# One row pair a slot, y ahead of the turn, and the last output tile in slot 3 of a state-space stage

### What is the reference?

```python
proj = einsum('bsd,od->bso', rmsnorm(x) * norm_w, in_proj_w)      # gate, hid, B, C, dt
hBC = silu(causal_conv(proj[..., DIN:DIN + CONV_DIM], conv_w, conv_b))
L = exp(segsum(A * dt))                                          # exp(acs[i] - acs[j])
M = einsum('bcihn,bcjhn->bcijh', C, B) * L                       # within a chunk
y = M @ (hid * dt) + (earlier chunk's state through C, exp(acs)) + Dp * hid
yg = y * silu(gate)
yg = yg * rsqrt(mean(yg * yg over each group) + EPS) * gnorm_w
out = einsum('bsd,od->bso', yg, out_proj_w)
return x + out
```

### Which lines change?

Four things move. On TensorE the y products of tile s-2 come ahead of the turn of tile s-1, and the output products of tile 7 go from slot 2 to slot 3. On VectorE the four sums into x_acc go from the end of slot 2 to slot 3, ahead of `to_tokens`, and the row pairs are subtracted one a slot from slot 4 to slot 2 (before, slot 7 did two). On ScalarE the magnitudes follow one a slot, pair 4 now in slot 0, and the exponentials of pairs 0 to 3 stand in slot 0 ahead of the tap of C and of the silu of B (before, behind both). On the DMA queue a tile's refill comes ahead of the weight refill. The loop's body starts at slot 4.

```diff
-ABS_AT = {5: (0,), 6: (1,), 7: (2,), 8: (3, 4), 1: (5,), 2: (6,), 3: (7,)}
-ODD_AT = {4: (0,), 5: (1,), 6: (2,), 7: (3, 4), 0: (5,), 1: (6,), 2: (7,)}
-EXP_AT = {0: (0, 1, 2, 3), 4: (4, 5, 6, 7)}
+CUT = 4
+ODD_AT = {4: 0, 5: 1, 6: 2, 7: 3, 8: 4, 0: 5, 1: 6, 2: 7}
+ABS_AT = {5: 0, 6: 1, 7: 2, 8: 3, 0: 4, 1: 5, 2: 6, 3: 7}
...
             def slot(at, last=False):
                 s, g = at.s, at.g
+                if at.tile(3):
+                    refill_tile(*at.tile(3), last)
                 if s + 4 < PAIRS:
                     refill_w(g, s + 4)
...
-                if at.tile(3):
-                    refill_tile(*at.tile(3), last)
...
                 if at.new and s == 0:
+                    if not early_rows:
+                        exps(g, 0)
+                        exps(g, 1)
                     tap_c(g)
                 elif one:
                     silu_gate(*one)
                 if at.new and not (last and 2 * s + 4 >= HV):
                     split_hi(g, 2 * s + 4)
                 if at.new and s == 0:
+                    if not early_rows:
+                        exps(g, 2)
+                        exps(g, 3)
                     silu_bc(g, 0)
                 elif one:
                     silu_hid(*one)
                 if three:
                     square(*three)
-                if at.new:
-                    for u in ABS_AT.get(s, ()):
-                        if s < 4:
-                            magnitudes(g, u)
-                        elif not last:
-                            magnitudes(g + 1, u)
-                    if not early_rows:
-                        for u in EXP_AT.get(s, ()):
-                            exps(g, u)
+                if at.new and s == 4:
+                    for u in range(4, U):
+                        exps(g, u)
+                if at.new and s in ABS_AT and not early_rows:
+                    if s < CUT:
+                        magnitudes(g, ABS_AT[s])
+                    elif not last:
+                        magnitudes(g + 1, ABS_AT[s])
...
                 if three:
                     low_wo(*three)
+                if s == 3 and at.before is not None:
+                    add_out(at.before)
                 if one:
                     to_tokens(*one)
-                if s == 2 and at.before is not None:
-                    add_out(at.before)
-                if at.new:
-                    for u in ODD_AT.get(s, ()):
-                        if s < 4:
-                            odd_dif(g, u)
-                        elif not last:
-                            odd_dif(g + 1, u)
+                if at.new and s in ODD_AT:
+                    if s < CUT:
+                        odd_dif(g, ODD_AT[s])
+                    elif not last:
+                        odd_dif(g + 1, ODD_AT[s])
...
                 if at.new:
                     project(g, 2 * s + 1)
-                if at.tile(4):
+                if s == 3 and at.before is not None:
+                    out_proj(at.before, U - 1)
+                elif s != 2 and at.tile(4):
                     out_proj(*at.tile(4))
+                if at.tile(2):
+                    within(*at.tile(2))
                 if at.tile(1):
                     transposes(*at.tile(1), at.before)
                 if at.new and s == 1:
                     pair_products(g, at.before)
-                if at.tile(2):
-                    within(*at.tile(2))
```

More of the change, by code:

```diff
@@ L341, in slot @@
                                             ).then_inc(rstd_ready, 1)
-            for s in range(3):
+            for s in range(CUT):
                 slot(Slot(s, 0))
             with pool.Fori(0, GROUPS - 1) as g:
-                for s in range(3, SLOTS):
+                for s in range(CUT, SLOTS):
                     slot(Slot(s, g))
-                for s in range(3):
+                for s in range(CUT):
                     slot(Slot(s, g + 1, g))
-            for s in range(3, SLOTS):
+            for s in range(CUT, SLOTS):
                 slot(Slot(s, GROUPS - 1))
-            for s in range(3):
+            for s in range(CUT):
                 slot(Slot(s, GROUPS, GROUPS - 1, False))
@@ L505, in _ @@
             slot(Slot(2, 0))
+            slot(Slot(3, 0))
             with act.Fori(0, GROUPS - 1) as g:
-                for s in range(3, SLOTS):
+                for s in range(CUT, SLOTS):
                     slot(Slot(s, g))
-                for s in range(3):
+                for s in range(CUT):
                     slot(Slot(s, g + 1, g))
-            for s in range(3, SLOTS):
+            for s in range(CUT, SLOTS):
                 slot(Slot(s, GROUPS - 1), last=True)
-            for s in range(3):
+            for s in range(CUT):
                 slot(Slot(s, GROUPS, GROUPS - 1, False))
```

### What did one profiled run look like?

How to read it: one execution, slowest core, us unless ns; L and a number is a source line. 1 busy time by engine, 2 the same in 40 slices (tenths; PEclk the granted TensorE clock), 3 DMA queues, 4 the chain that set the end, 5 groups by cost and what they waited for, 6 DMA issues and landing times. The chain is left out here.

```text
span 1192.1 us, 18771 instructions
## 1 busy us (share of the span) xinstructions
PE 1035.8 (87%) x5842; PEld 734.3 (62%) x5842; DVE 838.4 (70%) x1232; ACT 644.7 (54%) x1118; POOL 399.3 (33%) x322
## 2 busy tenths in 40 slices
PE   3469998998999898899899989889878798887996
PEld 1357777877877777787787778778652233234442
DVE  4758878878887887888788787787555687623323
ACT  1387575765756757576675766746301366630200
POOL 0005534543543544454455354445600000000000
PEclk9679999999999999999999989999978699997998
DMA  4514342443353344244244424362003611000000
GB/s 146 195 49 138 120 157 91 150 150 102 134 159 123 126 129 146 83 167 149 85 144 145 146 106 150 122 213 89 10 32 116 278 41 40 20 1 0 1 1 35
DMA packets 45456, 127.70 MB, mean 107 GB/s; under 512 B 7280, under 2 KB 13040, under 8 KB 44528
## 3 DMA queue, kind: packets, MB, share of 16 engines
q1 hardware_dynamic: 45424, 127.29, 31.9%
HBM read 123.46 MB, written 3.80 MB: 107 GB/s over the span
## 5 line engine op out<-in xcount | busy, mean ns | idle before, releaser
L789 PE MATMUL proj_ps<-h_hi,w_hi 128*128 128x512 f32 x576 | 237.0, 411 | 8.0 <-DVE w_lo L580 4.5
L590 DVE SCALAR_TENSOR_TENSOR conv_acc<-proj_ps,conv_w,conv_acc 128x510 f32<-128x510 f32 (+2 forms) x240 | 178.8, 745 | 78.1 <-ACT conv_acc L396 57.4
L789 PE MATMUL proj_ps<-h_lo,w_hi 128*128 128x512 f32 x576 | 227.6, 395 | 0.0
L789 PE MATMUL proj_ps<-h_hi,w_lo 128*128 128x512 f32 x576 | 227.1, 394 | 0.0
L396 ACT ACTIVATE conv_acc<-proj_ps,conv_b,conv_w 128x512 f32<-128x512 f32 x80 | 62.2, 777 | 209.6 <-PE proj_ps L789 209.6
L311 POOL TENSOR_TENSOR y_tmp<-y_tmp,gate 128x512 f32<-128x512 f32 x64 | 104.3, 1630 | 206.8 <-DVE y_tmp L629 206.8
L304 POOL TENSOR_TENSOR off_mat<-off_mat,cb_off 128x512 f32<-128x512 f32 x64 | 93.8, 1466 | 140.7 <-DVE cb_off L655 102.1
L622 DVE TENSOR_TENSOR m_mat<-m_mat,cb 128x512 f32<-128x512 f32 x128 | 136.2, 1104 | 0.3
L789 PEld LDWEIGHTS proj_ps<-h_hi,w_hi 128*128 128x128 f32 x576 | 110.0, 191 | 41.0 <-issue 19.4
L580 DVE TENSOR_TENSOR w_lo<-w_raw,w_hi 128x512 fp32r<-128x512 f32 x144 | 113.3, 807 | 19.1 <-ACT w_hi L390 18.9
L789 PEld LDWEIGHTS proj_ps<-h_hi,w_lo 128*128 128x128 f32 x576 | 109.7, 190 | 24.6
(11 more groups left out here) (233 smaller groups left out, 1698.7 us busy)
## 6 DMA issues: line engine op xcount, KB each, us to landing
w_raw<-in_w_main SPq DMA_DIRECT2D x72, 512.0 KB, 3.3
m_mat<-acs_rows SPq DMA_DIRECT2D x64, 512.0 KB, 5.5
wo_raw<-in_w_out SPq DMA_DIRECT2D x32, 512.0 KB, 4.5
off_mat<-exp_acs SPq DMA_DIRECT2D x64, 256.0 KB, 4.6
w<-in_w SPq DMA_DIRECT2D x2, 3072.0 KB, 16.2
q_st<-q_parts_d SPq DMA_DIRECT2D x48, 64.0 KB, 2.3
early_space<-in_ctxT SPq DMA_DIRECT2D x1, 2048.0 KB, 9.2
k_st<-k_parts_d SPq DMA_DIRECT2D x48, 32.0 KB, 1.8
```

The costliest lines, as they stand in the source:

```text
L590: ins = nc.vector.scalar_tensor_tensor(acc[:, :, k:], src[:, :, :SEQ - k], conv_w[:, col, KC - 1 - k], acc[:, :, k:], ALU.mult, ALU.add)
L789: ins = nc.tensor.matmul(ps[:], w[:, n % WR, k, :], h[:, k, :], start=k == 0 and i == 0, stop=k == KD - 1 and i == 2)
```

### How long did it take before?

| what | value |
|---|---|
| median of 3 runs (1194.15 to 1198.35) | 1197.61 us |
| the profiled execution: time / span | 1193.87 us / 1192.1 us |
| granted TensorE clock of it, mean share | 0.938 |
| PE, DVE, ACT, POOL busy over the span | 87%, 70%, 54%, 33% |
| 200 to 300 us: PE, DVE, ACT, POOL busy in 100 us | 93.25, 82.84, 66.76, 48.76 us |
| clock granted, 200 to 300 us | 0.98 |
| from hid of a slot 8 to that of the next group (149.52 to 250.34 us) | 100.8 us |
| y products of one tile (436.66 to 438.20 us) | 1.5 us |
| load of a row pair, median from issue to landing | 5.5 us |

### What happened to the run time?

The kernel now needs 4.4% less time.

The kernel after takes 1142.41 us (median of 4 runs, 1140.48 to 1145.38) against 1195.88 us of the kernel before in the same comparison: ratio 0.9558, 95% interval 0.9522 to 0.9595. The profiled execution took 1142.42 us, its span fell from 1192.1 to 1140.6 us. That is 53 us less; 24 us had been forecast.

The account below looks back on a forecast made before the run. TensorE was taken to bound the state-space stage, idle mainly at the turn's waits for hid. Terms -3.0 - 2.2 - 0.2 + 1.7 + 0.3 gave -3.4 us a group, times seven about -24 us: likeliest 1174 us, range 1163 to 1189.

Parts of the forecast that it names:

- TensorE sets the pace, and its waits are the turn's waits for hid: State-space stage's eight groups: TensorE busy 93 of each 100 us, nearly all idle time the turn awaiting hid, 48.4 us.
- the price of a wait: TensorE's turn waits in the state-space stage: removing them counted as -3.0 and -2.2 us a group, nothing for the clock.
- The row load causes slot 8's wait, -3.0 us: VectorE's 2.94 us row-load wait in slot 7; one pair a slot, subtracted later, loaded ahead of weights: -3.0 us a group.
- Spreading the pairs puts 1.7 us more into slot 1: Slot 1: ScalarE filled from slot 0, no y products as filling, so the 0.95 us wait grows by about 1.7 us.
- 0.9 us are left of slot 3's wait: Slot 3's 3.13 us wait: sums moved to slot 3, y products ahead of the turn, 0.9 us left, -2.2 us.
- The y products fill the small waits: TensorE's small waits in other slots vanish with y products ahead of the turn as filling: -0.2 us a group.
- The way to slower, exponentials ahead of the tap of C: Slots 1 and 4: C's convolution delayed, fourth half projection waits, sums hold VectorE; +1.1 us a group, 1205 us; slower 0.05.

### Why the direction was right and the size too small

The main cause of the 53 us: each pass from group to group lost two waits of TensorE, for the turn (the transposes of a tile) waiting for hid, 2.6 us on the mean in slot 8 and 3.1 us in slot 3, and with them the stretches at half clock behind such waits. A pass fell from 100.14 to 93.37 us: 4.2 us of it waiting, 2.6 us the same matmuls run faster. The forecast had 3.4 us a pass, all of it waiting.

- "TensorE sets the pace, and its waits are the turn's waits for hid": right. They fell from 6.9 to 2.7 us a pass, and the stage shrank with them.
- The step that failed is the price of a wait. The forecast took 3.0 us of waiting as 3.0 us of time and put the clock behind it at nothing, without a reason; it gave back 2.6 us a pass, about 18 of the 29 us by which the forecast fell short. In the trace of before, matmuls behind such a wait start 0.43 us apart instead of 0.23 for some microseconds, which cost 1.6 us after a wait of 3.04 us. The trace had shown it: y products of 1.07 us where slots without such a wait have 0.61. That this is the clock and not other work is shown by filling the two waits of the kernel before with matmuls of no use: the cause of the waits was left as it was, 22 matmuls a pass came on top, and a pass fell from 100.14 to 97.86 us at a granted clock of 1.00, the kernel by 1.4%. The Trainium skill, page "TensorE: Matmul & The Clock Gate", Part 1, has the clock stepping between 1.2 and 2.4 GHz with how busy the engine has lately been; the two start distances, 0.43 against 0.23 us, a factor of 1.9, agree roughly with these levels.
- "The row load causes slot 8's wait, -3.0 us": right in cause, and the wait is gone; the 3.0 us were those of one pass, the longest of seven, whose mean was 2.6 us. But the forecast named three edits as one cause. Only the order of the load was needed: on the kernel before, a tile's refill put ahead of the weight refill and nothing else ended the wait and gave 1168.6 us against 1189.0 us, for the load had stood 9.4 us behind the weights' wait.
- "Spreading the pairs puts 1.7 us more into slot 1": about right. With the load order and the spreading on the kernel before, slot 1's wait went from 0.95 to 2.64 us and the kernel took 1183.3 us, worse than with the load order alone. In the kernel after, the wait is 2.4 us (1.4 us more) and the clock drops behind it in two of the six passes. With two pairs put back into slot 7 it took 1131.8 us, 92.2 us a pass.
- "0.9 us are left of slot 3's wait": too careful, nothing is. VectorE's sums run from 468.48 us, while TensorE is at y products and a turn, and its step behind the turn (`to_tokens`) comes straight after them. With the turn ahead of the y products again slot 3 did not wait either, so the y products were not needed for this. Putting sums and output products back into slot 2 of the kernel after gave 1177.1 us: VectorE's delay went through GpSimd's gating to the off matrix (an operand of the y products), and the y products waited 3.23 us for it.
- "The y products fill the small waits": right in kind. With the turn ahead again the kernel after took 1159.5 us, and slot 2 waited 1.72 us instead of 0.27.
- The way to slower, exponentials ahead of the tap of C, did not come about: no projection matmul appears among TensorE's waits in the kernel after between 100 and 800 us. The exponentials' move was not run by itself.
- The seven passes account for most of it: 7 x 6.8 = 47 us of the 51.5 us by which the span fell (six passes are measured, the seventh is taken to be like them). What makes up the rest, in the first and the last group, was not taken apart.

How much each edit is worth can't be added up from these runs: the load order is measured on the kernel before, the spreading, the sums and the order of the y products on the kernel after, and the half clock behind a wait that is left varies from pass to pass.

### What carries over to other kernels?

Price a wait of the busiest engine by the rows behind it, not by its own length: compare the same matmuls just after the wait and in a slot that did not wait. Before spreading or moving work, look at where the late operand's load was issued; a wait for something else ahead of it in the queue may be all there is, and then one exchange of two lines does it. An operation that is to fill a wait has inputs of its own: check that every engine on their way is early enough, for otherwise the wait only moves to the filler.

### What did the hardware show unexpectedly?

The half clock behind a wait is not a fixed price. In the kernel before with a tile's refill put ahead of the weight refill and nothing else, a wait of 3.13 us was followed at once by y products at their full-clock times, while the passes next to it stood at 0.97 and 0.98 of the clock. The timeline of PE there:

```profile
384.75 0.66 PE L823 MATMUL tr_ps<-ident,hid 128*128 128x128 f32 x4 [3.13 <-ACT hid L410]
...
386.05 0.61 PE L839 MATMUL y_ps<-m_mat,hc 128*64 128x128 f32 x8
```

In the kernel after, the same wait of 2.4 us costs 1.6 us more in some passes than in others (94.44 against 92.83 us, at 0.98 and 1.00 of the clock), and with 1.79 us the drop was in none of six passes. In the kernel before, slot 3's wait (3.12 to 3.23 us) was followed by slow matmuls in all seven passes, slot 8's behind 2.38, 2.81 and 3.04 us but not behind 2.30, 2.48, 2.60 and 2.78 us, so the length of the wait alone does not decide it. Why one wait is followed by it and its like is not stays open.
